# Scores of a cross-attention with block-masked keys: one 128-row product, or two 64-row ones

**Trace summary.** One profiled execution on the slowest core, in us unless ns is written; L12 is line 12 of the kernel. 1 busy time (PEld: TensorE's weight loads), 2 busy tenths in 40 slices (PEclk: granted clock), 3 DMA queues, 4 the chain that ended last, 5 costly groups with the idle time before them and its releaser, 6 DMA issues.

```text
span 1118.8 us, 24415 instructions
## 1 busy us (share of the span) xinstructions
PE 1007.5 (90%) x6840; PEld 891.8 (80%) x6841; DVE 641.7 (57%) x1874; ACT 461.0 (41%) x1088; POOL 310.0 (28%) x523
## 2 busy tenths in 40 slices
PE   4999999999999964999999999958999999929995
PEld 3788888888888854999999999837888888827774
DVE  2667777777777643333323333136899989745552
ACT  1344444444444412444454444413444434306663
POOL 3111212212221131222222223110133323235774
PEclk9999999999999956999999999979999999758998
DMA  6112211123111004110111101021122221032331
GB/s 189 51 51 77 93 59 59 59 70 102 64 59 50 11 24 113 39 33 30 38 34 38 33 29 32 5 78 34 50 68 68 68 65 59 20 91 80 101 104 37
DMA packets 57099, 66.10 MB, mean 59 GB/s; under 512 B 12894, under 2 KB 50903, under 8 KB 57056
## 3 DMA queue, kind: packets, MB, share of 16 engines
q1 hardware_dynamic: 48176, 46.77, 14.3%
q0 software_dynamic: 6816, 16.86, 4.2%
q10 hardware_dynamic: 2064, 1.98, 0.6%
HBM read 45.69 MB, written 21.72 MB: 60 GB/s over the span
## 4 chain that ended last, share of the span: by engine, by line
PE 71%; DVE 14%; issue 7%; POOL 2%; ACT 2%; DMA 1%; DVEq 1%; ACTq 1%; SPq 0%; POOLq 0%
PE ps L947 16%; PE ps L958 15%; PE ps L778 10%; PE ps L755 7%; PE ps L724 5%; PE ps L764 4%; PE ps L736 2%; DVE scratch L1062 2%; PE ps L797 2%; PE ps L739 2%; DVE scratch L1058 2%; DVE scratch L1034 2%; PE ps L822 2%; PE ps L933 1%; PE ps L810 1%
## 5 line engine op out<-in xcount | busy, mean ns | idle before, releaser
L947 PEld LDWEIGHTS ps<-scratch 128*128 128x128 f32 x1560 | 186.4, 195 | 17.3 <-issue 8.2
L947 PE MATMUL ps<-scratch 128*128 128x128 f32 x1560 | 193.3, 280 | 3.9 <-ACT scratch L663 3.0
L778 PEld LDWEIGHTS ps<-scratch 77*128 77x128 f32 x1536 | 189.0, 197 | 6.0 <-DVE scratch L1076 1.6
L778 PE MATMUL ps<-scratch 77*128 77x17 f32 (+1 forms) x1536 | 185.1, 267 | 1.0 <-DVE scratch L1076 0.5
L958 PE MATMUL ps<-w2sb,scratch 128*128 x780 | 185.0, 384 | 0.5 <-ACT scratch L671 0.5
L958 PEld LDWEIGHTS ps<-w2sb,scratch 128*128 128x128 f32 x780 | 142.2, 190 | 22.6 <-issue 1.8
L671 ACT ACTIVATE scratch<-ps,b1T 128x128 f32<-128x128 f32 x390 | 109.4, 379 | 115.7 <-PE ps L958 115.5
L420 POOL TENSOR_TENSOR scratch<-scratch,eps 128x1 f32<-128x1 f32 (+1 forms) x142 | 26.6, 187 | 415.9 <-DVE scratch L1014 143.2
L755 PE MATMUL ps<-scratch 128*128 128x308 f32 x384 | 124.9, 450 | 8.4 <-DVE scratch L1034 6.0
L552 ACT ACTIVATE scratch<-ps 77x512 f32<-77x512 f32 x192 | 103.5, 589 | 48.8 <-PE ps L764 47.7
L1318 DVE TENSOR_SCALAR scratch<-scratch 128x256 f32<-128x256 f32 x78 | 32.3, 414 | 152.2 <-PE ps L933 139.4
(11 more groups left out here) (141 smaller groups left out, 1301.5 us busy)
## 6 DMA issues: line engine op xcount, KB each, us to landing
scratch<-slot_rows SPq DMA_DIRECT2D x78, 129.0 KB, 2.1
w1sb<-in_L_ffn_w_dram SPq DMA_DIRECT2D x16, 512.0 KB, 4.4
w2sb<-in_L_ffn_w_dram SPq DMA_DIRECT2D x16, 512.0 KB, 5.2
xres<-in_x_dram SPq DMA_DIRECT2D x16, 256.0 KB, 5.0
xres<-x_between_layers SPq DMA_DIRECT2D x16, 256.0 KB, 2.7
scratch<-in_ctx_dram SPq DMA_DIRECT2D x32, 77.0 KB
w1sb<-in_L_ffn_W_dram SPq DMA_DIRECT2D x16, 128.0 KB, 2.1
w2sb<-in_L_ffn_W_dram SPq DMA_DIRECT2D x16, 128.0 KB, 2.1
```

The costliest lines, as they stand in the source:

```text
L778: ins = pe.matmul(ps[:, 6, h * (d + 1):(h + 1) * (d + 1)], pt_sb[g][:, k, :], vaug[:, h * (d + 1):(h + 1) * (d + 1)], start=True, stop=True)
L947: ins = pe.matmul(ps[:, 2 * r + n // 4, (n % 4) * P:(n % 4 + 1) * P], w1_tile[:, k, n * P:(n + 1) * P], f_xT[:, k, :], start=(k == 0), sto ...
```

**Starting point.**

| | before |
|---|---|
| time of the kernel, median of 3 runs | 1122.93 us |
| the profiled execution's own time | not recorded apart from the three (1122.9, 1122.93, 1125.41 us) |
| the profiled execution's span, first to last instruction | 1118.8 us |
| TensorE busy with products | 1007.5 us, 90% |
| VectorE busy | 641.7 us, 57% |
| ScalarE busy | 461.0 us, 41% |
| GpSimd busy | 310.0 us, 28% |
| share of the chain that ended last, TensorE | 71% |
| of it, the scores' products (L755) | 7% |
| mean granted TensorE clock | 0.943 |

**Reference program.**

```python
# layer 0: 16 heads of 16, Z = 77 context rows; triangular mask
qry = (layernorm(x) @ w_q + b_q).reshape(B, S, 16, 16)
key, val = split(ctx @ w_kv + b_kv)                 # each (B, 77, 16, 16)
logits = einsum('bshd,bzhd->bhsz', qry, key) - triu(ones(S, Z)) * 1e12
out = einsum('bhsz,bzhd->bshd', softmax(logits), val)
x = x + tanh(g_xattn[0]) * (out @ w_out + b_out)
x = x + tanh(g_ffn[0]) * top1_experts(layernorm(x), E=8, hidden=1024, gate of the top 2)
# layer 1: 8 heads of 32, the mask given as an input
scores = einsum('bshd,bthd->bhst', qh, kh) * 32 ** -0.5 + mask * -1e9
x = x + tanh(g_xattn[1]) * (softmax(scores) @ vh)
x = x + tanh(g_ffn[1]) * top1_experts(layernorm(x), E=8, hidden=256)
return x
```

**Modification.** The block of `kbd` is no longer 128 partitions by 8 (layer 0) or 4 (layer 1) heads' columns a chunk. Each half of 64 partitions holds only its own heads' columns: 4 heads in layer 0, 2 in layer 1, with both halves in the same columns. `headmask` is narrowed to fit, and the copies of `make_kbd` write half as many columns. `scores` issues one product for each half, which reads 64 partitions of the queries and of the keys, with half 0 into the unit's first PSUM bank and half 1 into its second. In layer 0 that is again two products of 308 columns; in layer 1 it is four of 154 (two chunks, two halves). `weigh_v` reads the heads of layer 1 in the new order.

```diff
--- before.py
+++ after.py
@@ -40,14 +40,15 @@
 RING = 6
 ROW = D + 2
 HG = 4
+ROWS = P // 2
 GZ = HG * Z
 LG0 = GZ
 RK0 = LG0 + TPB * E
 CT0 = RK0 + TPB * E
 
 ATT = {
-    0: dict(H=16, hpc=8, units=4, mask_val=1e12),
-    1: dict(H=8, hpc=4, units=2, mask_val=1e9),
+    0: dict(H=16, hpg=4, units=4, mask_val=1e12),
+    1: dict(H=8, hpg=2, units=2, mask_val=1e9),
 }
 HIDDEN = {0: 1024, 1: 256}
 H_RING = 3
@@ -128,7 +129,7 @@
         bv = sb("bv", [Z, D])
         tg = sb("tg", [P, 4])
         ident = sb("ident", [P, P])
-        headmask = {0: sb("headmask0", [P, 8]), 1: sb("headmask1", [P, 4])}
+        headmask = {0: sb("headmask0", [P, 4]), 1: sb("headmask1", [P, 2])}
         maskneg = sb("maskneg", [P, TPB, Z])
         wr = sb("wr", [P, NC, E])
         brb = sb("brb", [P, E])
@@ -168,7 +169,7 @@
         (xhat, xT, ctxs, cT, qT, kbd, vaug, vnext, p0, p1, pt0, pt1, attn, attnT, xst, mv, veps, rstd, mx, rinv,
 
          r_x, r_st, r_mv, r_veps, r_rstd, lg, is_top, slot_of, tmax, tmax2, slot_f
-         ) = carve([P, TPB, D], [P, NC, S], [Z, D], [P, NC, Z], [P, NC, S], [P, NC, 8 * Z], [Z, 16 * 17], [Z, 16 * 17],
+         ) = carve([P, TPB, D], [P, NC, S], [Z, D], [P, NC, Z], [P, NC, S], [P, NC, HG * Z], [Z, 16 * 17], [Z, 16 * 17],
                    [P, 2, GZ], [P, 2, GZ], [Z, HG, P], [Z, HG, P], [P, D], [P, NC, P],
                    [P, TPB, 6], [P, TPB, 2], [P, TPB], [P, TPB], [P, 2 * HG], [P, 16],
                    [P, TPB, D], [P, TPB, 6], [P, TPB, 2], [P, TPB], [P, TPB], [P, TPB, E], [P, TPB, E], [P, TPB, E],
@@ -394,11 +395,13 @@
                                channel_multiplier=1)
 
             for L in (0, 1):
-                n, d = ATT[L]["hpc"], P // ATT[L]["hpc"]
-                link(pool.affine_select(headmask[L][:], headmask[L][:], pattern=[[-d, n]], compare_op=ALU.is_ge,
-                                        fill=0.0, base=0, channel_multiplier=1))
-                link(pool.affine_select(headmask[L][:], headmask[L][:], pattern=[[d, n]], compare_op=ALU.is_ge,
-                                        fill=0.0, base=d - 1, channel_multiplier=-1))
+                n, d = ATT[L]["hpg"], D // ATT[L]["H"]
+                for g in range(2):
+                    half = headmask[L][g * ROWS:(g + 1) * ROWS]
+                    link(pool.affine_select(half, half, pattern=[[-d, n]], compare_op=ALU.is_ge,
+                                            fill=0.0, base=0, channel_multiplier=1))
+                    link(pool.affine_select(half, half, pattern=[[d, n]], compare_op=ALU.is_ge,
+                                            fill=0.0, base=d - 1, channel_multiplier=-1))
 
             pool.affine_select(maskneg[:, 0, :], maskneg[:, 0, :], pattern=[[-1, Z]], compare_op=ALU.is_gt,
                                fill=-ATT[0]["mask_val"], base=0, channel_multiplier=1).then_inc(const_made, 1)
@@ -692,7 +695,7 @@
         def _(pe):
             pe.wait_ge(const_made, 2)
             for L in (0, 1):
-                U, H, hpc = (ATT[L][k] for k in ("units", "H", "hpc"))
+                U, H, hpg = (ATT[L][k] for k in ("units", "H", "hpg"))
                 d = D // H
 
                 def turn_x(b):
@@ -747,12 +750,12 @@
                     wait(pe, A["sub_done", L], n - 1)
                     if L == 0 and u == 1:
                         wait(pe, R["lg_done", L], b - 2)
-                    for g in range(2):
-                        if L == 0:
-                            lhs, rhs = qT[:, u % 2, (u // 2) * P:(u // 2 + 1) * P], kbd[:, u % 2, g * GZ:(g + 1) * GZ]
-                        else:
-                            lhs, rhs = qT[:, g, u * P:(u + 1) * P], kbd[:, g, 0:GZ]
-                        ins = pe.matmul(ps[:, 2 * buf + g, 0:GZ], lhs, rhs, start=True, stop=True)
+                    w, j = hpg * Z, u // 2 if L == 0 else u
+                    for q, c in enumerate((u % 2,) if L == 0 else range(NC)):
+                        for g in range(2):
+                            half = slice(g * ROWS, (g + 1) * ROWS)
+                            ins = pe.matmul(ps[:, 2 * buf + g, q * w:(q + 1) * w], qT[half, c, j * P:(j + 1) * P],
+                                            kbd[half, c, 0:w], start=True, stop=True)
                     ins.then_inc(A["s_ps", L], 1)
 
                 def turn_p(b, u):
@@ -774,7 +777,7 @@
                     for g in range(2):
                         pe.wait_ge(A["pt_sb", L], 2 * n + g + 1)
                         for k in range(HG):
-                            h = (u % 2) * 8 + g * HG + k if L == 0 else g * HG + k
+                            h = (u % 2) * 8 + g * HG + k if L == 0 else (k // hpg) * HG + g * hpg + k % hpg
                             ins = pe.matmul(ps[:, 6, h * (d + 1):(h + 1) * (d + 1)], pt_sb[g][:, k, :],
                                             vaug[:, h * (d + 1):(h + 1) * (d + 1)], start=True, stop=True)
                     ins.then_inc(A["av_ps", L], 1)
@@ -1032,9 +1035,9 @@
                     wait(dve, A["s_ps", L], U * b)
                     for c in range(NC):
                         ins = dve.scalar_tensor_tensor(
-                            out=kbd[:, c, 0:hpc * Z].rearrange("p (h z) -> p h z", h=hpc),
-                            in0=ps[:, 7, c * Z:(c + 1) * Z].unsqueeze(1).broadcast_to([P, hpc, Z]), scalar=bk[:, c:c + 1],
-                            in1=hm[:].unsqueeze(2).broadcast_to([P, hpc, Z]), op0=ALU.add, op1=ALU.mult)
+                            out=kbd[:, c, 0:hpg * Z].rearrange("p (h z) -> p h z", h=hpg),
+                            in0=ps[:, 7, c * Z:(c + 1) * Z].unsqueeze(1).broadcast_to([P, hpg, Z]), scalar=bk[:, c:c + 1],
+                            in1=hm[:].unsqueeze(2).broadcast_to([P, hpg, Z]), op0=ALU.add, op1=ALU.mult)
                     ins.then_inc(A["kbd_done", L], 1)
 
                 def make_v(b):
```

**Forecast.** It took TensorE to bound the kernel where the change acts. From 1122.9 us it took 16.6, 6 and 7 and added 10, about 1103; it said 1105 us, range 1086 to 1124.

**After the run.** Change in run time: +0.87%.

The change made the kernel slower: 1130.32 us, median of 4 runs (1128.78 to 1132.88), against 1122.91 us. The ratio is 1.0087, 95% interval 1.0062 to 1.0112: a small loss of 7.4 us, but clear of the noise, where 18 us less were forecast.

What follows compares the result with a forecast made beforehand.

Steps and rivals of the forecast that it cites:

- TensorE bounds both stages: Attention of both layers: TensorE busy 386.98 of 410 us in layer 0, less dominant in layer 1, 247.98 of 275.
- 6 us of saving from overlap: Layer 1 scores: three pairs of 154-column passes overlap, 0.39 us a unit, 12.5 us over 32 units, half counted.
- Only one of the passes overlaps: Layer 0 scores: half 0's second pass beside half 1's first, three steps for four, 0.26 us a unit, 16.6 us.
- Going to 64 rows and back: Around each of 96 units of scores: array changes row use, assumed 0.1 us a unit, 10 us lost.
- The sum at full clock: Whole kernel: 1122.9 - 16.6 - 6 - 7 + 10, about 1103 us; the clock was not mentioned.
- 16.6 + 3 us less a share of the 10: Layer 0: 16.6 us from overlapping passes, 3 from the keys' copy, against 10 over both layers for row-use changes.
- The narrow keys bring 7 us: Masked key copy halves: some 0.2 us a batch comes through, 3 us in layer 0, 4 in layer 1.
- The way to the other side: Scores: halves do not overlap, row-use changes cost 96 x 0.32 = 31 us against 7 of keys, 1147; slower 0.15.
- a term put at nothing: TensorE's granted clock: the prediction has no term for it and gives it no size.

**Why the prediction was wrong.**

The forecast was 1105 us, 18 less; measured were 1130.32, 7.4 more (ratio 1.0087, 1.0062 to 1.0112), outside its range of 1086 to 1124. **The main cause is the clock that TensorE was granted.** In 14 batches of layer 0's attention it stood at its low level (1.2 instead of 2.4 GHz) for 44.3 us after the change and for none before. At full clock these batches would have taken 314.4 us instead of 327.1; they took 333.3. And in layer 0 the loss hangs on one place. A batch there has four units of scores (blocks of 128 query rows with 8 heads). With the last unit put back to 128-row products the low clock of these batches was gone, they took 314.5 us, and the kernel took 1103.72. With the first two units put back instead, and the last two on 64 rows, they had 37.5 us of low clock and took 335.5, the kernel 1123.82; with the last two put back they had none, and the kernel took 1104.0. (All three have 128-row products over the narrow keys in layer 1 too. Such a product adds up the scores of two heads, so they are probes and not replacements.)

Point by point:

- *TensorE bounds both stages.* Right for layer 0: at full clock the batch followed TensorE's sequence, from 23.56 to 22.56 us. In layer 1 the forecast called TensorE less dominant and counted 6 us of saving from overlap. Nothing of it shows: its four last full batches at full clock took 54.22 us with the 64-row products and 54.28 with 128-row products over the same narrow keys, while TensorE's idle time rose from 0.7 to 2.9 us. The query projection behind a unit of scores waited for a copy of ScalarE for 2.7 us in these four batches, with the 128-row products for 0.7, and took up most of what the scores gave.
- *Only one of the passes overlaps, 0.26 us saved a unit.* Wrong in the mechanism. Two halves run side by side in both passes. Starts of the four passes of one unit, in us: 309.811 and 309.818, then 310.174 and 310.181; before, one every 0.26. The passes themselves thus take half the time, 0.52 us less. The Trainium skill, page "TensorEngine Tiling (Array Packing)", section "Key Properties", says that different tiles can load weights and multiply in parallel; the trace agrees, with 7 ns between the starts.
- *Going to 64 rows and back costs 0.1 us a unit (assumed).* Too small. In two of the four units the stretch from the last start before the scores to the first start behind them fell from 1.15 to 0.92 us, so only 0.23 of the 0.52 us is left and 0.29 goes into the change of row use. Over the whole batch less is left: with narrow keys and 128-row products it takes 23.2 us, with the 64-row products 22.54, so 0.16 us a unit. A 64-row product of one column added before each unit, against the same on 128 rows, showed 0.20 us for the change of rows without overlap. The same page and section say that a change of tiling mode drains the engine; the trace agrees that time is lost there, and the figures are the trace's.
- *The sum at full clock.* It is right by luck, since the two errors cancel: forecast 0.26 - 0.10 = 0.16 us a unit, measured 0.16. For layer 0 the forecast had 16.6 + 3 us less a share of the 10, about 13 us; the 14 batches would have saved 12.7.
- *The narrow keys bring 7 us.* Too little: alone they took the kernel to 1107.42 us, 13 less than before. A layer 0 batch got 0.35 us shorter instead of 0.2, which makes 4.7 us in 14 batches, and layer 1's attention went from 224.8 to 217.0 us (in three kernels) where 4 us were forecast. The gain cannot be had by itself, because 128-row products over the narrow keys add up two heads.
- *The way to the other side was changes of row use that cost 0.32 us a unit with no overlap, 1147 us.* The direction came true, and so nearly did the price of a change of row use (0.29 us a unit in the passes themselves). The reason did not: the halves do overlap, and what made the kernel slower is the clock.

The step that failed is a term put at nothing: the sum took all that the change does not touch, and so the clock, as it stood before. The trace of before has the clock at 1.00 in every steady batch of layer 0, and the prediction does not ask whether the change moves it. It did: the 1 us saved a batch was paid in eight of the 14 batches with products at half clock, such as a query projection of 3.41 us instead of 1.97, and that came to 18.9 us in the 14 batches of layer 0.

What lowers the clock stays open; the runs show only what brings it about here. Changes of row use with all row work kept did it (one column on 64 rows: 37.5 us of low clock in layer 0; on 128 rows 3.4). Less row work with no change of row use did it as well (128 rows with half of the columns: 122.9 us, 1146.67 us in all), though there TensorE also waited more. Both halves' products on the same 64 rows, with no overlap, had 126.3 us. What would join them, that the array has less work per microsecond in a stretch that was already made of narrow products, is argued and not measured. Nor is the last unit the only place where the clock can fall: with the added column, and in six of the eight stretches with both products on the same 64 rows, it fell behind the values' products (`weigh_v`) and the scores of the next batch's first unit. Layer 1 lost clock too (60.4 us low against 23.9 before); its 64-row products were not tried alone. Its attention took 224.8 us before and 228.1 with the change. With 128-row products over the narrow keys it took 217.0 in three kernels but 224.5 in a fourth that ran the same code in layer 1, so part of that difference is how the clock happens to fall at the start of the stage.

**What to carry to other kernels.**

Where TensorE bounds a stage, a saving on it holds only as long as the granted clock does; look at the clock per batch, not at the busy share, in the first trace after the change. Try products that fill the array less in one place at a time, and leave full ones between narrow products first: the 64-row products in three of layer 0's four units, all but the one between the router's and the values' narrow products, were 27 us faster than in all units of both layers, 19 of them in layer 0's batches. (In that kernel the other units add up two heads' scores; one that keeps the output would need the wide keys for them, and was not run.) And take a change of two parts apart, even by kernels that leave something out: here the copy of half the width was worth 13 us, and the 64-row products, without which it has no use, lost that and 10 us more. And a saving on an engine is worth nothing where its next instruction waits for another engine, as in layer 1, where TensorE waited for ScalarE's copy instead.

**What the runs showed of the hardware that was not expected.**

- The busy share says nothing of this loss: in a batch at a mean clock of 0.87 TensorE was busy for 25.45 of 25.54 us, in one at full clock for 22.32 of 22.56. The Trainium skill, page "TensorE: Matmul & The Clock Gate", section "What's actually happening", has the clock set by how busy TensorE has been lately; the trace agrees only if busy is more than the profile's records of it, since these read over 99% where the clock fell.
- Taking work off TensorE can cost time: two 128-row products of 154 columns instead of 308, with the narrow keys, made the kernel 24 us slower than before (ratio 1.0196), with 122.9 us of low clock in 14 batches of layer 0 and none before.
- A product on one row group and one on the other, into two PSUM banks, start 7 ns apart, and their weights load side by side too (loads from 309.809 and 309.816 us, 183 ns each); float32 passes of 308 columns keep their duration on 64 rows (419 against 423 ns).
- Where the time of going to 64 rows and back is lost: the first pair of such passes started 0.09 us later behind the 128-row ones than a 128-row pass does (0.20 against 0.11 us), the next pair followed after 0.36 to 0.37 us, against 0.26 between 128-row passes, and the next 128-row product started 0.35 us behind the last pair, again against 0.26.
